# VectorE's order in attention: the older sequence's sums and reciprocal moved behind the current sequence's four operations

**Trace summary.** How to read it: one execution, slowest core, us unless ns; L and a number is a source line. 1 busy time by engine, 2 the same in 40 slices (tenths; PEclk the granted TensorE clock), 3 DMA queues, 4 the chain that set the end, 5 groups by cost and what they waited for, 6 DMA issues and landing times. The chain is left out here.

```text
span 936.9 us, 26722 instructions
## 1 busy us (share of the span) xinstructions
PE 842.0 (90%) x9681; PEld 738.1 (79%) x9682; DVE 456.5 (49%) x1644; ACT 535.1 (57%) x1401; POOL 358.4 (38%) x496
## 2 busy tenths in 40 slices
PE   6878689999999999776186999999999999999994
PEld 5767568888888887443086999999999999999994
DVE  3344468988888889465792222222222222222221
ACT  1455558777777777577164554555455545554550
POOL 4323313332223333233172544454444544454442
PEclk9899979999999999799597999999999999999997
DMA  9430022222100000144401233223322232223332
GB/s 290 155 103 3 1 78 74 64 96 62 53 13 13 13 3 4 51 169 169 185 1 29 47 48 54 46 45 46 52 48 45 46 51 49 45 45 50 50 41 23
DMA packets 42253, 57.55 MB, mean 61 GB/s; under 512 B 5329, under 2 KB 35345, under 8 KB 42161
## 3 DMA queue, kind: packets, MB, share of 16 engines
q0 software_dynamic: 14592, 19.93, 13.5%
q1 hardware_dynamic: 23360, 29.56, 9.9%
q10 hardware_dynamic: 4208, 6.83, 2.2%
HBM read 34.81 MB, written 19.20 MB: 58 GB/s over the span
## 5 line engine op out<-in xcount | busy, mean ns | idle before, releaser
L1282 PE MATMUL ps_h<-x_t,w_tile 128*128 128x128 f32 x2432 | 286.4, 277 | 1.7 <-ACT w_tile L1230 1.7
L1282 PEld LDWEIGHTS ps_h<-x_t,w_tile 128*128 128x128 f32 x2432 | 279.9, 194 | 2.1 <-ACT w_tile L1230 2.1
L1058 POOL DMA_INDIRECT out<-y_sb,dest x76 | 120.6, 1587 | 201.0 <-DVE source L1180 155.0
L1186 DVE TENSOR_TENSOR hidden_t<-gated,ps_h 128x512 f32<-128x512 f32 x76 | 52.3, 688 | 258.5 <-PE ps_h L1282 255.0
L1230 ACT ACTIVATE w_tile<-W 128x1024 f32 x152 | 152.3, 1049 | 24.9 <-issue 24.9
L586 POOL TENSOR_TENSOR probs<-probs,inv_sum 128x72 f32<-128x72 f32 (+2 forms) x192 | 77.0, 429 | 186.2 <-DVE inv_sum L769 186.2
L1291 PE MATMUL ps_y<-W,hidden_t 128*128 x608 | 143.7, 380 | 0.0
L1225 ACT ACTIVATE x_t<-ps_xt_moe 128x256 f32<-128x256 f32 x76 | 29.1, 383 | 179.5 <-PE ps_xt_moe L1272 179.5
L1291 PEld LDWEIGHTS ps_y<-W,hidden_t 128*128 128x128 f32 x608 | 110.0, 191 | 11.6
L1029 POOL DMA_INDIRECT x_in<-normed_rows,source x76 | 80.6, 1060 | 36.2 <-issue 22.4
L698 PE MATMUL ps_pt<-ident,probs 128*24 128x128 f32 (+2 forms) x576 | 89.4, 283 | 3.1 <-POOL probs L586 2.2
(11 more groups left out here) (159 smaller groups left out, 1320.6 us busy)
## 6 DMA issues: line engine op xcount, KB each, us to landing
W<-w SPq DMA_DIRECT2D x16, 512.0 KB, 4.8
W<-patches SPq DMA_DIRECT2D x18, 384.0 KB, 10.6
out<-h_out SPq DMA_DIRECT2D x35, 128.0 KB, 1.7
normed_rows<-xn SPq DMA_DIRECT2D x35, 128.0 KB, 1.7
W<-w ACTq DMA_DIRECT2D x8, 512.0 KB, 7.6
c_swap<-c_t SPq DMA_DIRECT2D x32, 69.8 KB, 2.1
rows<-txt ACTq DMA_DIRECT2D x3, 512.0 KB, 16.8
x_in<-normed_rows,source POOLq DMA_INDIRECT x76, 2.9
```

Source lines behind the costliest of these rows:

```text
L1058: pool.indirect_dma_start(out=out[:, :], out_offset=bass.IndirectOffsetOnAxis(ap=dest[par][:, 0:1], axis=0), in_=y_sb[par][:, :], in_offse ...
L1186: dve.tensor_tensor(hidden_t[1 - par][:, :, :].rearrange("p c t -> p (c t)"), gated[:, :], ps_h[1 - par][:, 1, :], ALU.mult).then_inc(hidd ...
L1282: mm = pe.matmul(ps_h[1 - par][:, half, c * P:(c + 1) * P], w_tile[1 - par][:, k, half * HID + c * P:half * HID + (c + 1) * P], x_t[1 - pa ...
```

**Old kernel.**

| what | before |
|---|---|
| median of 3 runs | 938.0 us |
| the profiled execution | 938.93 us, span 936.9 us |
| busy in the whole span | PE 842.0, DVE 456.5, ACT 535.1, POOL 358.4 us |
| busy in the stretch 240 to 300 us, inside attention | PE 60.00, DVE 53.45, ACT 47.61, POOL 18.05 us |
| granted TensorE clock in that stretch | 1.00 of full speed |
| a step there, from mark to mark (251.35 and 255.33 us) | 3.98 us |
| VectorE's wait for the scores before the mark (L752) in it | 0.40 us |
| the subtraction (L777, three instructions) in it | 1.07 us |

**Task.**

```python
h = jnp.concatenate([tok(x), txt], axis=1)              # 64 x 69 x 256
# attention of layernorm(h): 16 heads of 16, q and k from low-rank projections
scores = jnp.einsum('bqhd,bkhd->bhqk', q, k) / math.sqrt(float(DH))
mask = jnp.tril(jnp.ones((S, S), dtype=scores.dtype))
scores = scores * mask
scores = jnp.where(scores == 0, -jnp.inf, scores)
attn = jax.nn.softmax(scores, axis=-1)
out = jnp.einsum('bhqk,bkhd->bqhd', attn, v).reshape(B, S, D)
h = h + out @ W_o.T
h = h + ffn(layernorm(h))                               # top 2 of 8 experts
```

**Change tried.** VectorE's program in a step was: mark (s-2), sums (s-3), mask (s-2), reciprocal (s-3), maximum and subtraction (s-2). It becomes: mark, mask, maximum, subtraction (s-2), then sums and reciprocal (s-3). No instruction is added or taken away but one wait (`inv_done`) ahead of the sums, on VectorE's own earlier reciprocal.

```diff
                     dve.scalar_tensor_tensor(masked[:, :], ps_s[par][:, 0:WIDTH], 0.0, blocked[:, :], ALU.is_equal,
                                              ALU.max).then_inc(zero_marked, 1)
-                if active(3):
-                    b3, x3 = s - 3, probs[(quarter - 3) % 4]
-                    dve.wait_ge(exp_done, b3 + 1)
-                    for k in range(3):
-                        last = dve.tensor_reduce(row_sum[:, 3 * k:3 * k + 3], by_slot(x3, k), AX.X, ALU.add)
-                    last.then_inc(sum_done, 1)
                 if active(2):
                     dve.wait_ge(zero_marked, b + 1)
...
                                              ALU.add).then_inc(masked_done, 1)
-                if active(3):
-                    dve.wait_ge(sum_done, b3 + 1)
-                    after(dve, probs_ready, s - 4)
-                    dve.reciprocal(inv_sum[1 - par][:, :], row_sum[:, :]).then_inc(inv_done, 1)
                 if active(2):
                     dve.wait_ge(masked_done, b + 1)
...
                     last.then_inc(shifted, 1)
+                if active(3):
+                    b3, x3 = s - 3, probs[(quarter - 3) % 4]
+                    dve.wait_ge(exp_done, b3 + 1)
+                    after(dve, inv_done, b3)
+                    for k in range(3):
+                        last = dve.tensor_reduce(row_sum[:, 3 * k:3 * k + 3], by_slot(x3, k), AX.X, ALU.add)
+                    last.then_inc(sum_done, 1)
+                    dve.wait_ge(sum_done, b3 + 1)
+                    after(dve, probs_ready, s - 4)
+                    dve.reciprocal(inv_sum[1 - par][:, :], row_sum[:, :]).then_inc(inv_done, 1)
```

**Outcome.** New time over old: 1.0187, so slower.

The changed kernel takes 955.96 us (median of 4 runs, 952.87 to 957.19) against 937.4 us before (median of 4, with one run more than the 3 of the first table): the ratio, estimated from all of these runs and so not quite that of the medians, is 1.0187, with a 95% interval of 1.0141 to 1.0233, so slower by 13 to 22 us. The traced execution, the longest of the four, took 957.19 us with a span of 955.1 us, 18.2 us more than the span before.

What follows compares the result with a forecast made beforehand. The prediction took TensorE to bound attention at 3.98 us a step. A turn late by 0.4 us, in a loop over two steps, adds 0.2 us a step, 12 us over 59 steps: from 938 to 950 us, range 943 to 958.

Steps and rivals of the forecast that it cites:

- TensorE bounds attention, VectorE has room: Attention: TensorE is busy throughout a 3.98 us step; VectorE waits 0.40 us for scores, and its 3.6 us of work still fits.
- From the start of the mark to the end of the reciprocal 3.63 us: VectorE in a step: four operations through the subtraction take 2.76 us, sums and reciprocal some 0.87, ending 3.63 us after the mark.
- 0.33 us of contention: VectorE's subtraction: 1.07 us beside GpSimd's multiply in a steady step, taken as 0.74 after the change.
- The multiply at 1.10 to 1.20 us: GpSimd's multiply: starts 0.07 us after the late reciprocal and takes 1.10 to 1.20 us.
- The escape that the forecast named: GpSimd's multiply, freed of the subtraction, takes 0.8 instead of 1.20 us; no turn waits, time stays 938; no separate chance given.
- mark and mask slow down beside it: Opposite risk on VectorE: mark and mask slow down beside GpSimd's multiply, for some 20 us; no separate chance given.
- A loop over two steps: TensorE's turn, ahead of the next-but-one scores: 4.95 + 3.42 = 8.37 us over two steps, 4.19 per step, 0.2 more.
- Twelve microseconds in all: Attention's total loss: 0.2 us more per step over 59 steps, 12 us.

**Why the prediction was right, and what it left out.**

The change moved VectorE's reciprocal from the middle of a step to its end; the forecast was 950 us, 943 to 958, from a step longer by 0.2 us. Measured were 955.96 us against 937.4, a ratio of 1.0187 (1.0141 to 1.0233).

The main cause: TensorE's turn of the probabilities (it transposes them before they are multiplied with the values) has to wait for GpSimd's multiply, which waits for the late reciprocal. In the trace after, the reciprocal ends 3.62 us instead of 1.85 us after the start of the mark (VectorE's first operation on the scores), the turn waits 0.34 us, and a steady step takes 4.202 us instead of 3.978; over 56 steps that is 12.5 us. The proof is the same VectorE order with TensorE's turn taken one step later: 937.38 us, ratio 0.9994, a step of 3.988 us.

Point by point:

- TensorE bounds attention, VectorE has room. Right: VectorE's wait for the scores grew from 0.40 to about 0.58 us, although its operations now stand one behind the other.
- From the start of the mark to the end of the reciprocal 3.63 us, read from the first sequence's four operations without GpSimd beside them. Measured 3.62. The subtraction lost its 0.33 us of contention (1.07 to 0.74 us) as forecast. The Trainium skill says, in "SBUF — State Buffer", section "SBUF: two separate sides", that a VectorE operation with two SBUF inputs and a GpSimd operation that reads SBUF exclude each other, and that the one that starts first goes on. The trace agrees: the subtraction, which began second, took 1.07 us beside the multiply and 0.74 without it.
- The multiply at 1.10 to 1.20 us. Measured 1.19 against 1.20 before: it gained nothing from no longer having the subtraction beside it. The escape that the forecast named, a multiply of 0.8 us, did not come, nor did mark and mask slow down beside it (0.60 and 0.60 us).
- A loop over two steps: 4.95 us from the end of the scores to their turn and 3.42 us from the turn to the end of the next scores behind it, halved, is 4.19 us a step. Measured 4.202. That the excess is halved was tested apart: with VectorE's order as before and 2.51 us of spare work on GpSimd, the step grew by 0.590 us, which is (2.51 - 1.33) / 2. With the reciprocal alone put last the step was 4.069 us, where the same sum gives 4.07.
- Twelve microseconds in all. Too small: against the 18.6 us between the medians, 12.5 lie in the steady steps, and the sum counted these only; the filling of the pipeline is the term that was missed. The first five steps took 4.9 us more in one trace of the changed kernel and 9.2 in another, with TensorE at half clock (granted 0.50) through most of them. Of that, 1.6 us in each trace is the first turn, which stands that much later behind the second mark; and 1.1 us of the 4.9 is the very first step, which ran at half clock and ends before the moved instructions run for the first time. All of the kernels traced in which the steady turn waits for GpSimd had 4.5 to 9.2 us more there; with the turn one step later it was 0.6, with the sums and the reciprocal between maximum and subtraction 0.8 and 0.9. Half clock alone doesn't make the loss: with the turn one step later TensorE was at 0.50 from before 124 to 138 us, but the first turn came only at 136.58. It is whole steps with a turn in them that cost, 7.2 us each at half clock. Another 0.7 us came in the last two steps, and 2.5 us behind the last mark (1.3 in the second trace); 2.3 us were saved ahead of attention's first mark (1.9 in the second trace), before any moved instruction runs. What made these last two differences is not shown.

How much half clock the filling costs differs from execution to execution: 4.9 and 9.2 us in the two traces. The spread of the changed kernel's runs, from 952.87 us (mean clock 0.960) to 961.32 (0.948), fits this. The Trainium skill says of the clock, in "TensorE: Matmul & The Clock Gate", section "What's actually happening", that the number of matmuls run at the low clock varies between runs of the same kernel. The two traces agree: in the first the clock was at 0.50 from before attention's first mark until 139 us, in the second it was at full speed from 123 to 129 us and then at 0.50 until 153 us, and the same five steps took 23.83 and 28.14 us.

Left open: why the clock stays at half for so long in these fillings, and whether it could do so without the later turn: the kernel before has one trace, in which it did not, and its 22 runs lie between 934.98 and 942.03 us. The length of the wait for the first probabilities doesn't order it. Open, too: the kernel with the sums between maximum and subtraction had a steady step of 3.98 us in both of its traces (937.8 and 937.2 us) and a median of 944.76 us in its timed runs, with no trace of a slower one.

**What to carry to other kernels.**

Before a result is moved later within an engine's program, follow it to the next engine in order that consumes it, and compare the new arrival with that consumer's turn, not with the idle time of the engine between: GpSimd was idle 2.8 us a step before and 3.0 us after, and its multiply still lay on the critical chain after. What exceeds the slack is divided by the number of steps that the loop spans (here two), and a consumer moved by one step, for one more buffer, takes the loss away. Add a term for the filling of the pipeline: the delay counts there once and is not halved (1.6 us here), and each whole step that falls into a stretch of half clock took 7.2 us instead of 4.0; no run here shows how to forecast the number of such steps, so this term widens the range.

**What had not been expected of the hardware.**

- Which of the two engines pays for contention depends on who begins. In the kernel before, the multiply began first: it took 1.20 us and the subtraction 1.07 instead of 0.74. With the reciprocal ahead of the subtraction, the subtraction began 0.17 us earlier and took 0.78, and the multiply took 1.40 instead of 1.19.
- How long TensorE stays at half clock in the filling doesn't follow from how long it waited before. Its wait for the first probabilities was 1.95 us in the kernel before, and it was back at full speed at 135 us. With sums and reciprocal between maximum and subtraction the wait was 2.94 us, and full speed was back at 134 us; with the reciprocal alone last it was 2.71 us, and half clock lasted until 140 us. In the second trace of the changed kernel it was 3.51 us, and the granted clock was 0.50 from 130 to 153 us, although the trace has TensorE busy without a pause from 131 us on.
